# Attention heads and their sums stored undivided to device memory, and the feed-forward masks spread by DMA in another order

### Which function is being tuned?

```python
    # self-attention
    logits = jnp.einsum('bihd,bjhd->bhij', q, k) * scale + pos_bias[None]
    attn = jax.nn.softmax(logits, axis=-1)
    out = jnp.einsum('bhij,bjhd->bihd', attn, v).reshape(B, S, D)
    return jnp.einsum('bsd,ed->bse', out, Wout)
...
    # feed-forward
    gate_scores = jax.nn.softmax(x @ w_gate_w + w_gate_b, axis=-1)
    _, top_idx = jax.lax.top_k(gate_scores, TOPK)
    mask = jax.nn.one_hot(top_idx, Ex, dtype=gate_scores.dtype).sum(axis=-2)
    masked = gate_scores * mask
    denom = masked.sum(axis=0, keepdims=True) + EPS
    route = masked / denom * capacity
    route_eb = jnp.transpose(route, (2, 0, 1))
    _, seq_ids = jax.lax.top_k(route_eb, K)
...
    h = jax.nn.gelu(jnp.einsum('ebkd,edh->ebkh', xg, W1) + b1[:, None, None, :], approximate=False)
    o = jnp.einsum('ebkh,ehd->ebkd', h, W2) + b2[:, None, None, :]
...
    x = x + _L0_attn_ref(_layernorm(x, axis=-1), ...)
    x = x + _L0_xattn_ref(_layernorm(x, axis=-1), ...)
    x = x + _L0_ffn_ref(_layernorm(x, axis=-1), ...)
```

### Which lines change?

In the loop, TensorE's turns and VectorE's divisions of the heads go. ScalarE and VectorE still copy in turn, each unit's copy is stored to device memory, and values carry ones in sixteen columns, so that sums lie there as rows beside the heads. In the last steps heads and sums of the first eight heads come back by DMA as rows of channels; the sums are inverted, spread, and multiplied on GpSimd. For the other eight the same happens in and behind the last step, half of it on VectorE. The projection runs in two halves, the first over heads 0 to 7. The large turns of the heads go.

In the feed-forward stage the gate logits of the last four tiles are made from rows that are not normalised, with centred weights and the scale applied behind; the digit constants are made in the tile loop; the last quarter's norm moves to GpSimd. Flags are chosen half by half. The first quarter's are spread by TensorE as before, those of quarters 2, 1 and 3 through device memory by DMA, and second products run in that order, four tiles together. Warm-up matmuls go in two places.

```diff
-        FIRST_TURNS = [(0, 0), (0, 1), (1, 0), (1, 1)]
         TURN_LAG, OUT_LAG = 3, 4
-        plan = [("oT", 0), ("oT", 1), ("wo", 0), ("oT", 2), ("norm2", 0), ("wo", 1), ("oT", 3), ("wo", 2), ("norm2T", 0),
-                ("norm2", 1), ("wo", 3), ("norm2T", 1)]
-        extras = {4: [("norm2", 2)], 6: [("norm2T", 2)], 7: [("norm2", 3)], 8: [("norm2T", 3), ("norm3", 0)],
-                  9: [("norm3T", 0)], 11: [("norm3", 1)], 13: [("norm3T", 1)], 15: [("norm3", 2)], 17: [("norm3T", 2)]}
+        plan = [("wo", 0), ("wo", 1), ("norm2", 0)] + [("wo", n) for n in range(2, 7)] + [("norm2T", 0), ("wo", 7), ("norm2", 1)]
+        extras = {1: [("norm2T", 1)], 4: [("norm2", 2)], 6: [("norm2T", 2)], 7: [("norm2", 3)], 8: [("norm2T", 3), ("norm3", 0)],
+                  9: [("norm3T", 0)], 11: [("norm3", 1)], 13: [("norm3T", 1)], 15: [("norm3", 2)], 17: [("norm3T", 2)], 12: [("centre", 0)]}
...
+        plan += [("raw", 14), ("gl", 12), ("gl", 13), ("norm3", 3), ("raw", 15), ("gates", 0), ("gl", 14), ("gl", 15), ("gateT", 0)]
...
-        W1_EARLY, W1_NEXT = 4, 1
-        jobs += [("w1", k, "act") for k in w1_order[:W1_EARLY]]
+        W1_EARLY, W1_NEXT = 3, 1
+        jobs += [("w1", k, "act") for k in w1_order[:W1_EARLY]] + turns("norm3T", 3)
...
+        quarters = (0, 2, 1, 3)
+        out_order = [4 * n + i for n in quarters for i in range(4)]
+        jobs += [("mask", m, "dve") for m in range(NM)] + [("w2", t, "dve") for t in out_order]
...
+            def store_heads(padded_head, b, o, done):
+
+                v = bass.AP(tensor=d_ho.tensor, offset=padded_head * (2 * DH * TOK) + b * S,
+                            ap=[[D, 4], [TOK, 2 * DH], [1, D]])
+                sp.dma_start(v, o_sb[:, o, :]).then_inc(done, 16)
+
+            def store_unit(it, u):
+
+                sp.wait_ge(heads_out[(u + 1) % 2], it * 2 + u // 2 + 1 + u % 2)
+                store_heads(it * 2 + (u + 1) // 2, (u + 1) % 2, (u + 1) % 2, heads_stored[(u + 1) % 2])
...
+            def load_raw(k, dst, chunk, rows, cols, done):
+
+                head = 1 + chunk * (H // CC) + rows.start // DH
+                v = bass.AP(tensor=d_ho.tensor, offset=(head * 2 + k) * DH * TOK + cols.start,
+                            ap=[[2 * DH * TOK, (rows.stop - rows.start) // DH], [TOK, DH], [1, cols.stop - cols.start]])
+                sp.dma_start(dst[rows, chunk, cols], v).then_inc(done, 16)
...
+            def spread_inverses(src, head, n, done, stored):
+
+                sp.wait_ge(inverted, stored)
+                v = bass.AP(tensor=d_inv.tensor, offset=head * TOK, ap=[[src.shape[1], src.shape[0]], [1, src.shape[1]]])
+                sp.dma_start(v, src).then_inc(inv_stored, 16)
+                sp.wait_ge(inv_stored, 16 * stored)
+                row = head % (H // CC) * DH
+                v = bass.AP(tensor=d_inv.tensor, offset=head * TOK, ap=[[TOK, n], [0, DH], [1, TOK]])
+                sp.dma_start(sums_T[row:row + n * DH, head // (H // CC), :], v).then_inc(done, 16)
+
+            def last_unit(b, done, stored):
+
+                sp.wait_ge(inverted, stored)
+                v = bass.AP(tensor=d_rec.tensor, offset=b * (2 * DH * S), ap=[[D, 4], [S, 2 * DH], [1, D]])
+                sp.dma_start(v, inv_unit[:, b, :]).then_inc(inv_stored, 16)
+                load_raw(0, lnT[:, :, :], 1, slice(P - DH, P), slice(b * S, (b + 1) * S), done)
+                sp.wait_ge(inv_stored, 16 * stored)
+                sp.dma_start(sums_T[P - DH:P, 1, b * S:(b + 1) * S], d_rec[b, DH:2 * DH, :]).then_inc(done, 16)
...
                     sp.wait_ge(qk_done, it * TILES + TPB * (u + 1))
                     load_stack(it * 2 + 2 + u // 2, u)
+                    store_unit(it, u)
+
+            for o in range(2):
+                sp.sem_inc(heads_stored[o], 16)
+            with sp.Fori(0, STEPS - 3) as it:
+                attention(it)
+            all_stored(H - 1)
+            load_sums(sums_a, 0, H // 2, P, sums_in[0])
+            load_raw(0, lnT[:, :, :], 0, slice(0, P), slice(0, TOK), chunk_in)
+            attention(STEPS - 3)
+            spread_inverses(sums_a, 0, H // 2, chunk_in, 1)
+            attention(STEPS - 2)
+            store_unit(STEPS - 1, 0)
+            all_stored(2 * (H - 2) - 1)
+            load_sums(sums_b[0:96, :], H // 2, H // 2 - 2, P, sums_in[1])
+            load_raw(0, lnT[:, :, :], 1, slice(0, 96), slice(0, TOK), first_in)
+            store_unit(STEPS - 1, 1)
+            spread_inverses(sums_b[0:96, :], H // 2, H // 2 - 2, first_in, 2)
+            store_unit(STEPS - 1, 2)
+            all_stored(2 * (H - 1) - 1)
+            load_sums(sums_c, H - 2, 1, DH, sums_in[2])
+            load_raw(0, lnT[:, :, :], 1, slice(96, 112), slice(0, TOK), first_in)
+            store_unit(STEPS - 1, 3)
+            spread_inverses(sums_c, H - 2, 1, first_in, 3)
+            all_stored(2 * H - 2)
+            last_unit(0, first_in, 4)
+            sp.wait_ge(heads_out[1], STEPS * 2 + 1)
+            store_heads(H, 1, 1, heads_stored[1])
+            all_stored(2 * H - 1)
+            last_unit(1, second_in, 5)
...
+            for hf in range(2):
+                cols = slice(hf * 512, (hf + 1) * 512)
+                sp.wait_ge(chosen, hf + 1)
+                sp.dma_start(d_sel[:, cols], sel_b[0:P:8, cols]).then_inc(sel_out, 16)
+                sp.wait_ge(sel_out, 16 * (hf + 1))
+                for n in range(2 - hf, 4, 2):
+                    spread_flags(sp, n, 0)
+            for i, t in enumerate(out_order):
+                sp.wait_ge(out_done, i + 1)
+                sp.dma_start(out.rearrange("b (t p) c -> (b t) p c", p=P)[t], o_out[:, i % 4, 0:D]).then_inc(stored[i % 4], 16)
...
+            def scale(chunk, g):
+
+                cols = slice(g * 512, (g + 1) * 512)
+                pool.tensor_tensor(lnT[:, chunk, cols], lnT[:, chunk, cols], sums_T[:, chunk, cols], ALU.mult).then_inc(pool_scaled, 1)
...
+                    if scales and k % 2 == 1:
+                        pool.wait_ge(chunk_in, 32)
+                        scale(0, u)
...
+            pool.wait_ge(last_stats, 1)
+            i_ = ln_order.index(("norm3", 3))
+            after(pool, "norm3T", (1, 1))
+            for i in range(4):
+                pool.tensor_scalar(xn[:, i_ % 2, i, :], xt[:, 12 + i, :], mv[:, i, 0:1], ln_s[:, 2, i:i + 1],
+                                   ALU.subtract, ALU.mult).then_inc(ln_done if i == 3 else ln_tile, 1)
             pool.wait_ge(thr_known, 1)
-            pool.tensor_scalar(equal, rr, r_s[:, 1:2], None, ALU.is_equal).then_inc(equal_done, 1)
+            for hf in range(2):
+                cols = slice(hf * 512, (hf + 1) * 512)
+                pool.tensor_scalar(equal[:, cols], rr[:, cols], r_s[:, 1:2], None, ALU.is_equal).then_inc(equal_done, 1)
...
-                        u = g // TPB
-                        act.wait_ge(pv_done, it * TILES + TPB * (u + 1))
-                        heads((u - 1) % 2)
...
+                        act.wait_ge(pv_done, it * TILES + TPB * (g // TPB + 1))
+                        act.wait_ge(heads_stored[1], (it * 2 + g // TPB // 2 + 1) * 16)
+                        act.activation(o_sb[:, 1, :], ps[:, 7, 0:D][:, ::-1], ACT.Copy).then_inc(heads_out[1], 1)
...
-                    pe.wait_ge(finished, it * UNITS + u + 1)
+                    pe.wait_ge(heads_out[o], it * 2 + u // 2 + 1)
...
-            def turn(wait, o):
-
-                pe.wait_ge(heads_out if o else dve_heads, wait)
-                for t in range(2):
-                    last = pe.transpose(ps[:, 6 + o, D + t * P:D + (t + 1) * P], o_sb[:, o, t * P:(t + 1) * P], ident[:, :])
-                last.then_inc(turned, 1)
...
-                    if i % TPB == TURN_AT:
-                        turn(it * (UNITS // 2) + (i // SPAN + 1), (i // TPB + 1) % 2)
...
-            def turn_heads(b_, k, c):
-
-                for i in range(4):
-                    last = pe.transpose(b_[:, i * P:(i + 1) * P], o_all[:, 4 * k + i, DH + c * P:DH + (c + 1) * P], ident[:, :])
+            def project(b_, n, c):
+
+                for i in range(2):
+                    last = pe.matmul(b_[:, i * D:(i + 1) * D], lnT[:, c, (2 * n + i) * P:(2 * n + i + 1) * P],
+                                     woT[:, c, :], start=(c == 0 and i == 0), stop=(c == CC - 1), skip_group_check=True)
...
+            def scaled(k):
+
+                pe.wait_ge(dve_scaled, min(k, 1) + 1)
+                if k > 1:
+                    pe.wait_ge(pool_scaled, 4 + k - 1)
...
+            pe.wait_ge(pool_scaled, 4)
+            project(job(pe, "wo", 0), 0, 0)
...
+            for n in range(1, 4):
+                last = project(job(pe, "wo", n), n, 0)
+            last.then_inc(began, 1)
...
+                    if k == 4:
+                        for n in range(4, 8):
+                            project(job(pe, "wo", n), n, 0)
+                    scaled(k // 2)
+                    end(project(bank(index["wo", k]), k, 1))
...
```

(149 more changed lines are left out.)

290 lines of the change are left out of this document (137 added, 153 removed).

### What did one profiled run look like?

How to read it: one execution, slowest core, us unless ns; L and a number is a source line. 1 busy time by engine, 2 the same in 40 slices (tenths; PEclk the granted TensorE clock), 3 DMA queues, 4 the chain that set the end, 5 groups by cost and what they waited for, 6 DMA issues and landing times.

```text
span 594.9 us, 15144 instructions
## 1 busy us (share of the span) xinstructions
PE 562.0 (94%) x5584; PEld 331.1 (56%) x5584; DVE 455.0 (76%) x838; ACT 356.0 (60%) x454; POOL 266.3 (45%) x194
## 2 busy tenths in 40 slices
PE   8899998899999999999999999999999999978798
PEld 7784355444444444444444458457756778532486
DVE  3646623899999999999999977897897765678752
ACT  2543665999999999999999982233133332232000
POOL 3064662666666666666666646235145321000100
PEclk9799999999999999999999999999999999899999
DMA  9702555444444444444434201100000000000012
GB/s 239 237 11 85 184 171 174 133 150 145 147 143 146 147 146 145 147 145 146 142 129 137 86 2 43 35 1 0 0 2 2 0 1 1 2 0 1 10 62 72
DMA packets 30095, 53.06 MB, mean 89 GB/s; under 512 B 5900, under 2 KB 19004, under 8 KB 30060
## 3 DMA queue, kind: packets, MB, share of 16 engines
q1 hardware_dynamic: 28752, 52.36, 27.8%
q10 hardware_dynamic: 1308, 0.25, 0.4%
HBM read 43.88 MB, written 8.72 MB: 88 GB/s over the span
## 4 chain that ended last, share of the span: by engine, by line
PE 38%; SPq 27%; issue 15%; DVE 10%; DMA 6%; ACT 2%; POOL 2%; POOLq 1%; DVEq 0%; ACTq 0%
SPq L443 23%; PE ps L1110 6%; PE ps L1122 6%; PE ps L949 5%; PE ps L1164 5%; PE ps L974 4%; PE ps L992 3%; DMA side<-d_bound 3%; DMA big<-in_L_xattn_w_v_dram 2%; PE ps L1039 2%; DVE ring L1313 2%; SPq L453 2%; PE ps L835 1%; SPq L448 1%; PE ps L931 1%
## 5 line engine op out<-in xcount | busy, mean ns | idle before, releaser
L1313 DVE TENSOR_TENSOR ring<-ps,side 128x1024 f32<-128x1024 f32 x192 | 226.4, 1216 | 29.6 <-PE ps L974 27.4
L770 ACT ACTIVATE ring<-ring 128x1024 f32<-128x1024 f32 x192 | 192.5, 1056 | 4.5 <-DVE ring L1313 3.6
L580 POOL TENSOR_TENSOR ring<-ring,xn_f 128x1024 f32<-128x1024 f32 x64 | 153.5, 2399 | 89.4 <-ACT ring L765 89.4
L974 PE MATMUL ps<-side 97*32 97x512 bf16 x2048 | 139.7, 381 | 9.8 <-DMA side<-d_bound 5.0
L992 PE MATMUL ps<-ring,v_st 128*32 128x256 f32 x2048 | 133.3, 379 | 0.4 <-ACT ring L770 0.3
L992 PEld LDWEIGHTS ps<-ring,v_st 128*32 128x32 f32 x2048 | 61.5, 109 | 51.7 <-ACT ring L770 1.6
L974 PEld LDWEIGHTS ps<-side 97*32 97x32 bf16 x2048 | 47.2, 95 | 75.3 <-DVE ring L1313 15.7
L765 ACT ACTIVATE ring<-ps 128x1024 f32<-128x1024 f32 x64 | 64.8, 1013 | 2.8 <-PE ps L974 2.8
L637 POOL TENSOR_TENSOR ring<-ring,x_s 128x1024 f32<-128x1024 f32 x16 | 30.4, 1902 | 78.1 <-DVE x_s L1381 78.1
L804 ACT ACTIVATE ring<-ring 128x1024 f32<-128x1024 f32 x16 | 16.9, 1057 | 76.9 <-DVE ring L1409 76.9
L1122 PE MATMUL ps<-xvw,ring 128*128 128x256 f32 x256 | 57.9, 380 | 0.6 <-ACT ring L677 0.6
(11 more groups left out here) (205 smaller groups left out, 655.7 us busy)
## 6 DMA issues: line engine op xcount, KB each, us to landing
side<-d_line SPq DMA_DIRECT2D x16, 832.0 KB, 11.4
xn_f<-d_eline SPq DMA_DIRECT2D x16, 576.0 KB, 12.1
d_k<-side SPq DMA_DIRECT2D x8, 384.0 KB, 2.5
d_q<-ring SPq DMA_DIRECT2D x8, 384.0 KB, 2.6
side<-d_q SPq DMA_DIRECT2D x32, 96.0 KB
side<-d_k SPq DMA_DIRECT2D x32, 96.0 KB
xt<-in_x_dram SPq DMA_DIRECT2D x4, 512.0 KB, 12.7
side<-d_q SPq DMA_DIRECT2D x32, 64.0 KB
```

The source lines that it names most:

```text
L580: pool.tensor_tensor(r_, r_, eslab[:, u // 2, jt * P:jt * P + S], ALU.mult).then_inc(factor_done, 1)
L770: act.activation(r_, r_, ACT.Exp).then_inc(exp_done, 1)
L974: last = pe.matmul(ps[32 * c:32 * c + 32, 2 * slot_of[gi] + q, :], st_k[0:STACK, u, jt * P + 32 * c:jt * P + 32 * c + 32], st_q[0:STACK, u ...
L1313: dve.tensor_tensor(ring[:, g % TPB, :], ps[:, 2 * slot_of[g]:2 * slot_of[g] + 2, :].rearrange("p a b -> p (a b)"), slab[:, u // 2, at:at ...
```

### How fast was the old version?

| what | before |
|---|---|
| median of 3 runs | 595.68 us (595.55 to 598.56) |
| profiled execution, its own time | 596.63 us |
| span of the profiled execution | 594.9 us, granted TensorE clock 0.991 |
| busy | PE 562.0 (94%), DVE 455.0 (76%), ACT 356.0 (60%), POOL 266.3 (45%) |
| busy within 140 to 340 us (200 us) | PE 193.8, ACT 196.6, DVE 190.0, POOL 130.5 |
| VectorE reciprocals and divisions of heads, 120 to 380 us | 29 of 205 ns and 29 of 281 ns (with some of another form) |
| TensorE turns of single units, 120 to 380 us | 62 of 300 ns |

### What was expected?

Four stretches with different limits were summed, ScalarE limiting the attention loop: savings of 2, 2.5, 5 and 6.5 us, given as 16 us, from 595.7 to about 580 us, range 573 to 588.

### What happened to the run time?

Slower: a run takes 9.7% more time than it did.

The changed kernel takes 654.77 us (median of 4 runs, 653.77 to 655.74), the kernel before 596.95 us (4 runs, 595.55 to 598.56): a ratio of 1.0967, with a 95% interval of 1.0928 to 1.1007. It is 58 us slower. The profiled execution has 655.74 us of its own and a span of 653.5 us, at a granted clock of 0.953. Within 140 to 340 us TensorE is busy for 165.4 us, ScalarE for 169.0 and VectorE for 157.9, each some 28 to 32 us less than before.

The account below looks back on a forecast made before the run.

Parts of the forecast that it names:

- The attention loop: Attention loop: ScalarE limits, waiting only 3.9 us ahead of its exponentials; stores not needed for two units; 2 us saved.
- The strongest other way: Attention loop: stores delay loads, about 0.6 us per each of 32 units; about 602 us; slower by over 0.5%: 0.04.
- End of attention to the first cross-attention scores: Last unit's copy to first cross-attention scores, 21 us: turns go, half the projections fill the memory wait; 2.5 us saved.
- Last tile's statistics to the gate chain: Feed-forward, 9.7 us before: without norm, its turn and digit constants, remaining gate matmuls and turns need about half; 5 us saved.
- Threshold to the first second product: Feed-forward, 10.5 us before: half widths, one quarter's product and fewer mask matmuls bring an earlier start; 6.5 us saved.

Follow-up runs that it names:

- run 128: Not a run's number: outermost access length 128, in the kernel before plus 28 constant-tile stores, each written to one contiguous block; 601.47 us.

### Why was the prediction wrong?

The prediction was 580 us (573 to 588), 16 us gained; the kernel lost 58 us. One step decided it, and one more failed.

**The attention loop: the prediction said that "ScalarE is the limit", that "nobody needs" the new stores "for two units", and counted 2 us gained. This failed.** The loop took 53.6 us more. The main cause of the slowdown is the path of the loads: everything that SP issues goes through one DMA queue (62.2 of 63.7 MB in the changed kernel), which was already close to its limit before, and the change puts a store per unit and several bulk transfers into it. For the stores this is shown: added alone to the kernel before they cost 34 us. For the bulk transfers it is read from timelines. Nobody needs a store soon, but the operands of the next units move behind it. Two things in the profile of before said so. ScalarE was busy almost without a gap, but SP also issued almost without one: a group of loads of a k operand, 2.1 us when no slab (a head's bias, and its factors, 832 and 576 KB) is ahead of it, took 5 to 6.5 us behind the slabs. This is the timeline of SP before (start, busy time, line, transfer, count):

```profile
212.58 0.36 SPq L453 DMA_DIRECT2D side<-d_line  x1
213.30 0.34 SPq L453 DMA_DIRECT2D xn_f<-d_eline  x1
213.90 2.88 SPq L443 DMA_DIRECT2D side<-d_q  x3
216.88 5.40 SPq L443 DMA_DIRECT2D side<-d_k  x3
...
225.16 2.14 SPq L443 DMA_DIRECT2D side<-d_k  x3
```

And the chain of waits from 150 to 320 us gave those loads more than half:

```profile
by line: SPq L443 51.8%; DMA side<-d_bound 10.3%; issue 9.8%; PE ps L974 8.3%; PE ps L992 7.1%; SPq L453 3.3%; DVE ring L1313 3.2%; SPq L448 3.2%; PE ps L1001 1.1%; ACT ring L765 0.5%; DVE o_all L1295 0.3%; SPq L469 0.3%; ACT o_sb L757 0.2%
```

The mean DMA share of 0.43 hid it, since it averages 4 to 5 us at full share with some 10 us at about 0.2. In those 10 us the operands move in DMAs whose outermost runs are 3, 2 and 1 long, some five sixths of the bytes in those of 3 and 2, and the new stores have one of 4. With such stores of a constant tile added to the kernel before, and no engine of the loop waiting for them, it took 631.25 us instead of 597.29; with the same rows written as one block, outermost run 128, it took 601.47 us. That pair, equal in bytes, rows and DMAs, shows that the shape of the store costs about 30 us and its traffic about 4. The addresses of the pair differ too, but the split stores below keep the scattered addresses and lose the cost. The page "DMA: Bandwidth & Descriptors" of the Trainium skill states, under "Why a DMA increments its semaphore by 16 and not by 1", that a DMA runs on the largest number of engines up to 16 that divides the outermost dimension longer than 1 of both sides, and on this kind of queue on the lowest-numbered ones. The number agrees with the pair of runs, whose stores added 4 and 16 packets of under 512 B each, and fits the shares near 0.2 (3 of 16 would be 0.19); which engines they are no run here shows.

In the changed kernel this is one part of three: the steps with the stores alone lost 16 us, step 0, with a late start of the first copies, 9.7, and the two steps with bulk transfers (heads and inverses of sums moved 1 MB at a time) 28.8. With a second pair of copy buffers, the first copies let go early and each store split into four DMAs of 32 rows, it took 635.75 us, 19 us less, with steps 0 to 4 of the loop at about 32 us as before; without the split the same kernel took 663.69. Against the changed kernel step 0 is 10.3 us shorter, steps 1 to 4 are 12.3 us shorter, and steps 5 and 6 give 5.7 us back. The remaining surplus of its loop is 34.5 us: 39.6 and 58.2 us in steps 5 and 6 where the kernel before has 31.8 and 31.5. In these steps stand the load of raw heads and the spread of inverses, 1 MB each. GpSimd's long wait for the spread is not the whole cause: with its products moved one step later step 6 fell to 46.4 us, but the last step rose from 28.3 to 39.4, where VectorE now waited 8.0 us for the sums of heads 8 to 13, and the kernel took 635.8 us. In its step 6 TensorE stood 12.7 us for an operand row, VectorE 13.6 us for a slab: SP had first waited 7.3 us for the store of the inverses, issued the spread, and only then the loads. How the 34.5 us divide between that blocked queue, the transfers' own time and the waits that the program puts behind them stays open; cut into DMAs of 16 rows instead of one with an outermost run of 8, the two transfers left steps 5 and 6 as long (86.8 us against 86.6, the kernel 639.84 us).

**The strongest other way, 602 us because the stores delay the loads of the loop, had the right mechanism and the wrong size.** It put 0.6 us on each of 32 units. Measured with the stores alone were 34 us over 28 units, 1.2 us each, and the bulk transfers, which it did not count in the loop, came on top.

**End of attention to the first cross-attention scores: 2.5 us gained, with the first half of the projection to fill the wait for the last unit's way through memory. This failed too.** From the last unit's product the stretch grew from 21.2 to 31.9 us. (From its copy, as the prediction counted, it is 19.0 us against 21.2, but the copy came at once before and 12.9 us after the product now.) The turns did go, but of the first half only one eighth, four matmuls of 1.1 us, ran ahead of the wait, and the last sums came back behind a 768 KB load and a spread of the same size in the same queue. The timeline of after:

```profile
404.97 1.13 PE L1151 MATMUL ps<-woT,lnT 128*128 128x256 f32 x4
412.84 0.36 SPq L500 DMA_DIRECT2D wT<-d_ho  x1
...
414.48 0.17 DVE L1414 TENSOR_REDUCE worst<-wT 128x1 f32<-128x16 f32 x1 [12.02 <-DMA wT<-d_ho]
...
417.90 0.42 DVE L1409 COPY o_sb<-ps 128x256 f32<-128x256 f32 x1
418.04 0.08 PEld L1164 LDWEIGHTS ps<-ident,worst 128*1 128x1 f32 x1 [12.35 <-DVE worst L1458]
...
418.21 5.25 PE L1151 MATMUL ps<-woT,lnT 128*128 128x256 f32 x12
```

VectorE waits 12.0 us for the sums of head 14, and only behind them in its program stands the copy of the last unit, whose product had ended at 405.0 us. TensorE stands as long: next in its program is a transposition of VectorE's test of the sums (L1164), and the rest of the first half stands behind that. The prediction named the chain of transfers but priced it as if its transfers met an empty queue. Another 4.1 us came between the scores and the first output product. No run isolated either stretch.

**Last tile's statistics to the gate chain, without the norm in between: 5 us gained. Right:** 9.7 to 4.9 us, 4.8 gained.

**Threshold to the first second product in half widths, and fewer mask matmuls: 6.5 us gained. Right:** 10.5 to 6.1 us and another 1.7 us behind it, 6.1 in all.

So the feed-forward terms held to half a microsecond, and the sum was wrong above all because the loop's limit had been read from the busiest engine alone.

### What carries over to other kernels?

Before adding a transfer "that nobody waits for", look at the queue that issues it: if it issues without a gap, or the same load takes longer to issue behind another, its DMA path may be the limit, as it was here at a mean DMA share of 0.43. Read that share in windows of a few microseconds, and mind the outermost dimension of a store: with 4 a store of 128 KB cost 1.2 us here, with 128 about 0.15. When a wait is taken away and the time stays, look for where it came back: here 11.8 us left one step and 11.1 returned in the next.

### What did the runs show of the hardware?

The DMA share told apart busy engines from moved bytes: while a 1 MB spread of inverses (each row of 8 KB read 16 times) ran as eight DMAs of 16 rows, the share was 1.06 at 131 GB/s, and 0.96 at 294 GB/s during the slab loads a few microseconds later. What makes the engines slow on the spread no run isolated.

The granted clock followed TensorE's holes: in the kernel whose stores go out as four DMAs each and whose GpSimd products come a step later it was 1.00 (2.4 GHz) from 330 to 333 us, in which TensorE was busy for 0.08 us, 0.50 (1.2 GHz) in the windows from 333 to 345 us, in the first 9 of which TensorE did nothing, and 0.73 in the next 3 us. So it is a consequence of the holes, and it lengthens the work after them: the first 16 score matmuls after the 7.4 us hole before 287.80 us took 1.90 us, where sixteen took 1.14 just before it.
